# Row sums of squares on ScalarE and an uncentred multiply, in place of VectorE's statistics, in every row tile of the layer norm

## The diff under test

In all row tiles ScalarE squares the product, scaled so that the row sum is the mean of squares (`sum_squares`, between ScalarE's `split_ctx` and its `modulation`); the squares themselves go into `soma`, whose contents have been used by then. GpSimd makes the inverse deviation out of that. VectorE multiplies the product by gamma without subtracting a mean, and waits for ScalarE's sum of a row tile before it does so. VectorE's `modulation` in `norm` comes after `finish(0)`; before, it came ahead of it.

```diff
+            def sum_squares(n, rows=KT):
+                need(act, sg_raw, n * KT + KT)
+                for j in range(rows):
+                    need(act, ln_rstd, n * KT)
+                    need(act, o_mm, n * KT + j + 1)
+                    act.activation(soma[:, j], psA[:, j], ACT.Square, scale=E ** -0.5, accum_out=mean_sq[:, j:j + 1])\
+                       .then_inc(ln_squared, 1)
...
             def soma_act(n, late_mod=False):
                 need(act, sg_raw, n * KT)
+                need(act, ln_squared, n * KT)
...
             def step(n, b_next, boundary=False, before_last=False):    # ScalarE
                 hidden(n + 1)
                 split_ctx(n + 1, (2, 3))
+                sum_squares(n)
                 modulation(n + 1)
...
             def last_step(n):                                          # ScalarE
                 last_gates(n)
                 temporal_gates(n, last=True)
+                sum_squares(n, KT - 1)
...
             def inv_std(n, rows=KT):                                   # GpSimd
                 need(pool, result, n * KT)
                 for j in range(rows):
-                    need(pool, ln_mv, n * KT + j + 1)
-                    pool.tensor_tensor(veps[:, j:j + 1], mv[:, j, 1:2], eps[:], ALU.add).then_inc(ln_eps, 1)
+                    need(pool, ln_squared, n * KT + j + 1)
+                    pool.tensor_tensor(veps[:, j:j + 1], mean_sq[:, j:j + 1], eps[:], ALU.add).then_inc(ln_eps, 1)
...
             def norm(n, last=False, first=False):                      # VectorE
-                def stats_of(j):
-                    need(dve, o_mm, n * KT + j + 1)
-                    dve.bn_stats(stats[:, j], psA[:, j]).then_inc(ln_stats, 1)
-                def aggregate(j):
-                    dve.bn_aggr(mv[:, j], stats[:, j]).then_inc(ln_mv, 1)
-                def centre(j):
-                    need(dve, ln_mv, n * KT + j + 1)
-                    stt(normed[:, j % 2], psA[:, j], mv[:, j, 0:1], gamma_b[:], ALU.subtract, ALU.mult)\
-                        .then_inc(ln_centred, 1)
+                def scale(j):
+                    need(dve, ln_squared, n * KT + j + 1)
+                    if j >= 2:
+                        need(dve, result, n * KT + j - 1)
+                    dve.tensor_tensor(normed[:, j % 2], psA[:, j], gamma_b[:], ALU.mult).then_inc(ln_scaled, 1)
...
                 if last:
-                    for j in range(KT - 1):
-                        stats_of(j)
-                        dve.wait_ge(ln_stats, n * KT + j + 1)
-                        aggregate(j)
-                        if j >= 1:
-                            finish(j - 1)
-                        if j == 2:
-                            dve.wait_ge(result, n * KT + j - 1)
-                        centre(j)
-                        if j == 2:
-                            finish(j)
+                    scale(0)
+                    scale(1)
+                    finish(0)
+                    scale(2)
+                    finish(1)
                     j = KT - 1
                     dve.wait_ge(result, n * KT + j - 1)
                     for h, (bank, some) in enumerate(last_halves):
                         dve.wait_ge(last_squared, h + 1)
                         dve.tensor_tensor(normed[:, j % 2, some], bank, gamma_b[:, some], ALU.mult).then_inc(last_scaled, 1)
+                        if h == 0:
+                            finish(j - 1)
...
-                stats_of(0)
-                for j in range(1, KT):
-                    if j == 2 and not first:
-                        modulation(n + 1)
-                    need(dve, ln_stats, n * KT + j)
-                    stats_of(j)
-                    aggregate(j - 1)
-                    if j >= 3:
-                        need(dve, result, n * KT + j - 2)
-                    centre(j - 1)
-                    if j == 2:
-                        finish(0)
-                need(dve, ln_stats, n * KT + KT)
-                finish(1)
-                aggregate(KT - 1)
-                need(dve, result, n * KT + 2)
-                centre(KT - 1)
+                scale(0)
+                scale(1)
+                finish(0)
+                if not first:
+                    modulation(n + 1)
+                scale(2)
+                finish(1)
+                scale(3)
                 finish(2)
                 finish(3)
```

More of the change, by code:

```diff
@@ L123, in build @@
         tr_last = sb("tr_last", [P, D, KT])
-        stats = sb("stats", [P, KT, 6])
-        mv = sb("mv", [P, KT, 2])
+        mean_sq = sb("mean_sq", [P, KT])
         veps = sb("veps", [P, KT])
@@ L170, in build @@
         turned, res_in, res_beta = sem("turned"), sem("res_in"), sem("res_beta")
-        ln_stats, ln_mv, ln_centred, ln_eps, ln_rstd, result = (
-            sem(f"ln_{n}") for n in ("stats", "mv", "centred", "eps", "rstd", "result"))
+        ln_squared, ln_scaled, ln_eps, ln_rstd, result = (
+            sem(f"ln_{n}") for n in ("squared", "scaled", "eps", "rstd", "result"))
         def need(eng, semaphore, count):
@@ L415, in gate_layer @@
                 for o in range(KT):
-                    need(pe, ln_centred, (n - 1) * KT + o + 1)
+                    need(pe, ln_scaled, (n - 1) * KT + o + 1)
                     gate_of_y(o)
@@ L465, in last_soma_layer @@
             def last_soma_layer(n):
-                pe.wait_ge(ln_centred, n * KT)
+                pe.wait_ge(ln_scaled, n * KT)
                 for o in range(KT):
@@ L766, in last_gates @@
                 act.wait_ge(sg_raw, n * KT)
+                act.wait_ge(ln_squared, n * KT)
                 soma_chunk(0)
@@ L811, in first_step @@
                 split_ctx(1, (2, 3))
+                sum_squares(0)
                 soma_act(1, late_mod=True)
@@ L838, in last_step @@
                 temporal_gates(n, last=True)
+                sum_squares(n, KT - 1)
                 for h, (bank, some) in enumerate(last_halves):
                     act.wait_ge(o_mm, n * KT + KT + h)
-                    act.activation(soma[:, 0, some], bank, ACT.Square, scale=E ** -0.5, accum_out=squares[:, h:h + 1])\
+                    act.activation(soma[:, KT - 1, some], bank, ACT.Square, scale=E ** -0.5, accum_out=squares[:, h:h + 1])\
                        .then_inc(last_squared, 1)
@@ L1157, in norm @@
             def norm(n, last=False, first=False):
-                def stats_of(j):
-                    need(dve, o_mm, n * KT + j + 1)
-                    dve.bn_stats(stats[:, j], psA[:, j]).then_inc(ln_stats, 1)
-                def aggregate(j):
-                    dve.bn_aggr(mv[:, j], stats[:, j]).then_inc(ln_mv, 1)
-                def centre(j):
-                    need(dve, ln_mv, n * KT + j + 1)
-                    stt(normed[:, j % 2], psA[:, j], mv[:, j, 0:1], gamma_b[:], ALU.subtract, ALU.mult)\
-                        .then_inc(ln_centred, 1)
+                def scale(j):
[3 more added lines that the diff above has]
+                    dve.tensor_tensor(normed[:, j % 2], psA[:, j], gamma_b[:], ALU.mult).then_inc(ln_scaled, 1)
                 def finish(j):
-                    need(dve, ln_centred, n * KT + j + 1)
+                    need(dve, ln_scaled, n * KT + j + 1)
                     if last:
```

## The computation

```python
x = x + subject_layer(x)                        # (2, 2048, 512)
gate_in = concatenate([x, causal_ema(x, tau_ctx)], -1)
gated = x * sigmoid(gate_in @ Wg.T + bg)
mod = 0.5 + sigmoid(gelu(x @ Wn1.T + bn1) @ Wn2.T + bn2)
temporal = blend of causal_ema(gated * mod[d], tau[d]), d = 0, 1
gate = sigmoid(temporal @ Wtemp.T + btemp)
soma = gelu(x @ Wsoma.T + bsoma)
out = (soma * gate) @ Wout.T
mu, var = out.mean(-1), out.var(-1)
x = x + (out - mu) / sqrt(var + 1e-05) * gamma + beta
```

## Where the time went without the edit

| | |
|---|---|
| time, median of 3 runs | 560.99 us (560.98 to 561.09) |
| profiled execution: its own time | 560.62 us |
| its span in the profile | 558.4 us |
| granted TensorE clock, mean | 0.999 |
| busy: TensorE | 553.0 us (99%) |
| busy: VectorE | 489.2 us (88%) |
| busy: ScalarE | 227.2 us (41%) |
| busy: GpSimd | 76.8 us (14%) |
| chain that ended last | TensorE 99% of the span |

### Profiler output for the unedited kernel

One profiled execution on the slowest core, in us unless ns is written; L12 is line 12 of the kernel. 1 busy time (PEld: TensorE's weight loads), 2 busy tenths in 40 slices (PEclk: granted clock), 3 DMA queues, 4 the chain that ended last, 5 costly groups with the idle time before them and its releaser, 6 DMA issues.

```text
span 558.4 us, 7059 instructions
## 1 busy us (share of the span) xinstructions
PE 553.0 (99%) x2450; PEld 458.3 (82%) x2450; DVE 489.2 (88%) x746; ACT 227.2 (41%) x383; POOL 76.8 (14%) x101
## 2 busy tenths in 40 slices
PE   9999999999999999999999999999999999999996
PEld 7888888888888888888888888888888888888885
DVE  6799999898998979899897996979969799699976
ACT  6886544213533135341444115441163421623251
POOL 0000023100240004200052000520005100051002
PEclk9999999999999999999999999999999999999999
DMA  7843120413013400243002240021400311005102
GB/s 239 277 135 87 38 76 0 138 27 102 0 40 113 113 0 0 75 150 98 16 1 90 62 113 1 1 113 38 113 0 0 114 38 39 0 1 151 39 0 75
DMA packets 32634, 37.86 MB, mean 68 GB/s; under 512 B 2770, under 2 KB 19666, under 8 KB 32610
## 3 DMA queue, kind: packets, MB, share of 16 engines
q1 hardware_dynamic: 32178, 37.14, 22.1%
q10 hardware_dynamic: 432, 0.41, 0.2%
HBM read 20.73 MB, written 8.42 MB: 52 GB/s over the span
## 4 chain that ended last, share of the span: by engine, by line
PE 99%; POOLq 0%; ACT 0%; DVE 0%; DVEq 0%; issue 0%; POOL 0%
PE psA L324 15%; PE psA L323 15%; PE psA L325 15%; PE psB L325 12%; PE psB L323 12%; PE psB L324 12%; PE psA L500 5%; PE psA L499 5%; PE psA L503 5%; PE psA L587 1%; PE psB L347 1%; PE psB L348 0%; PE psA L531 0%; PE psB L351 0%; PE psA L528 0%; PE psA L527 0%
## 5 line engine op out<-in xcount | busy, mean ns | idle before, releaser
L913 POOL TENSOR_TENSOR res<-res,beta_b 128x512 f32<-128x512 f32 x28 | 51.3, 1863 | 384.7 <-DVE xs_sgs L956 384.7
L1098 DVE TENSOR_TENSOR_SCAN tr<-decay,tr_last,tr 128x512 f32<-128x512 f32 x64 | 78.5, 1269 | 0.0
L712 ACT ACTIVATE cts<-tr 128x512 fp32r<-128x512 f32 x32 | 20.3, 633 | 97.0 <-DVE tr L1105 96.8
L956 DVE TENSOR_TENSOR cts<-tr,cts 128x512 fp32r<-128x512 f32 x64 | 50.5, 792 | 5.6 <-ACT cts L712 5.6
L1034 DVE TENSOR_TENSOR_SCAN tr<-decay,ctx_last,y 128x512 f32<-128x512 f32 x32 | 53.4, 1709 | 0.0
L737 ACT ACTIVATE th<-psA,half_b 128x512 f32<-128x512 f32 x24 | 16.5, 689 | 80.3 <-PE psA L325 80.3
L953 DVE SCALAR_TENSOR_TENSOR tr<-th,blend,mod 128x512 f32<-128x512 f32 x64 | 45.3, 749 | 1.1
L325 PE MATMUL psB<-xs_sgs,wl 128*128 128x512 f32 x116 | 45.1, 389 | 0.0
L323 PE MATMUL psB<-xs_sgs,wl 128*128 128x512 f32 x116 | 45.1, 389 | 0.0
L324 PE MATMUL psB<-xs_sgs,wl 128*128 128x512 f32 x116 | 45.1, 389 | 0.0
L323 PE MATMUL psB<-ys,wsoma 128*128 128x512 f32 x112 | 43.6, 389 | 0.0
(11 more groups left out here) (211 smaller groups left out, 1263.7 us busy)
## 6 DMA issues: line engine op xcount, KB each, us to landing
res<-normed SPq DMA_DIRECT2D x64, 128.0 KB, 2.7
out<-res SPq DMA_DIRECT2D x31, 256.0 KB, 2.0
xraw<-in_x_t SPq DMA_DIRECT2D x7, 1024.0 KB, 5.4
mod<-mod_rows SPq DMA_DIRECT2D x8, 512.0 KB, 3.4
res<-in_w_g SPq DMA_DIRECT2D x4, 256.0 KB, 4.7
res<-in_w_temp SPq DMA_DIRECT2D x4, 256.0 KB, 3.6
xraw<-in_w_out SPq DMA_DIRECT2D x4, 256.0 KB, 3.6
xraw<-in_w_subj SPq DMA_DIRECT2D x1, 1024.0 KB, 5.3
```

The costliest lines, as they stand in the source:

```text
L712: act.activation(cts[:, tr_slot(c), HI], tr0[:, c % 2], ACT.Copy).then_inc(bl_hi, 1)
L913: pool.tensor_tensor(res[:, j], res[:, j], beta_b[:], ALU.add).then_inc(res_beta, 1)
L956: return dve.tensor_tensor(dst, a, bits(hi), ALU.subtract)
L1098: dve.tensor_tensor_scan(buf, decay[:, 1 + d:2 + d].to_broadcast([P, N]), buf, tr_last[:, d, c:c + 1], ALU.mult, ALU.add).then_inc(trace, 1)
```

## Forecast, written ahead of the run

The prediction took TensorE to bound the kernel, so 26.6 us off VectorE would gain nothing, and no TensorE wait was expected from the added work. Its terms summed to about 0: 561.0 us, 8 times in 10 between 560.4 and 561.9.

## Timing with the edit

Run time stayed within half a per cent, up by 0.3%.

| | before | after |
|---|---|---|
| median of 10 runs | 560.88 us (560.32 to 561.44) | 562.37 us (562.15 to 563.69) |
| ratio, 95% interval | | 1.003 (1.002 to 1.004) |
| span of the profiled execution | 558.4 us | 560.3 us |
| busy: VectorE | 489.2 us | 463.4 us |
| busy: ScalarE | 227.2 us | 245.6 us |

The kernel became 1.5 us slower (0.27%), although VectorE was relieved of 25.8 us.

What follows compares the result with a forecast made beforehand.

Steps and rivals of the forecast that it cites:

- what bounds the kernel: Whole kernel: TensorE bounds it, busy 553.0 of 558.4 us; VectorE's time counts only where TensorE would wait or behind the last matmul.
- The tail behind the last matmul: End of kernel: the chain stays as it is; VectorE's new order ahead of it ends at about 555.0, before 555.39.
- I expect no TensorE wait from either: Soma layer: multiplies done 4 to 6 us into 10.9 us; gelus delayed up to 3.6 us, first needed after 5.9 us.
- The square itself: ScalarE's added square of 512 columns: estimated at about 0.9 us with its accumulator read.
- The multiplies: VectorE's four multiplies after the output layer: done some 4 to 6 us into TensorE's 10.9 us of soma layer.
- The rival: Modulation: factor's DRAM trip starts 1 to 2 us later; a 2.5 us delay gives about 562.2 us; no separate chance given.
- Slower by over 0.2%: Whole kernel's time: the outcome of a loss over 0.2%, given a chance of 11%.

## Afterwards

### Why the prediction was wrong

The prediction said 561.0 us, within 0.2% at 83%, and 560.4 to 561.9 us as the range; measured were 562.37 against 560.88 us before.

**The main cause.** In step 0 (the first of eight time tiles), four squares (0.57 us from one to the next) stand ahead of ScalarE's first gelu of the soma layer. Its end moves from 92.99 to 95.56 us, and TensorE, which must not overwrite the gelu's source before, waits 1.55 us, once in the whole run. Two runs show that this is all of it, to within half a us: with the first gelu put ahead of the squares in step 0 alone, and everything else left as changed, the kernel took 560.67 us against 560.7 before (ratio 0.9999, 0.999 to 1.0008); with the old kernel, its statistics kept, and four unused squares added at that place in step 0, it took 563.0 us with the same wait of 1.5 us (the surplus over the 562.4 us of the changed kernel is not in that wait; the profiled execution was already 0.9 us behind at 16 us).

**Right: what bounds the kernel.** TensorE is busy 99% of the span, and the prediction said that VectorE's time doesn't count as long as TensorE doesn't wait for it. VectorE lost 25.8 us of work; the time gained by that is nothing, as the 560.67 us of the kernel with the first gelu put ahead show, which keeps that relief. The tail behind the last matmul, forecast as unchanged, is 4.8 us in both traces.

**The step that failed: "I expect no TensorE wait from either".** "Either" are the multiplies of VectorE that free psA and the gelus of ScalarE that free psB. The prediction reckoned that the squares delay ScalarE's gelus by up to 3.6 us and that TensorE needs the first gelu 5.9 us after the output layer, and, without saying so, let the squares begin when the output layer ends. It did not ask when ScalarE gets there. In steps 1 to 5, the others with this layer, that holds: in step 1 the squares begin at 157.17, 0.9 us before the output layer's last matmul starts (158.07), and the first gelu then waits for TensorE, not the other way round (1.57 us in each of these steps). The timeline of ScalarE in step 1 of the changed kernel:

```profile
157.17 0.58 ACT L695 ACTIVATE soma<-psA 128x512 f32<-128x512 f32 x1
...
159.60 0.59 ACT L681 ACTIVATE h<-psB 2x512 f32<-2x512 f32 x1
161.76 0.69 ACT L703 ACTIVATE soma<-psB,vec 128x512 f32<-128x512 f32 x1 [1.57 <-PE psB L324]
```

In step 0 the order on VectorE is another: both pairs of context scans come behind the soma gate, while in later steps the first pair is done ahead of it. ScalarE's last context split, which waits for the last scan (0.55 us in step 0), therefore ends there only about 4.5 us after the output layer (92.4 against 87.9 us; the output layer's end is taken as 93.84 - 5.9), and of the 5.9 us only 0.85 were free behind the gelu. Four squares need 2.5. The square itself had been overestimated (0.9 us, for which the prediction names no row; it measured 0.593 with 0.204 for the read of its sum, overlapped to 0.57 from one to the next). With the right start and that size the sum would have been 92.39 + 2.48 + 0.69 = 95.56 against 93.84, a wait of 1.7 us. The multiplies, forecast to be done 4 to 6 us into the soma layer, were late in step 0 too: the last ended at 101.06 us, 12.6 us after that layer's start at 88.46. That cost nothing, since the gate layer overwrites its row tile only at 117.50.

**The rival's time was near, its mechanism wrong.** The prediction named a slower end at about 562.2 us, by a later modulation that would delay the last tile's final trace (VectorE's last input to TensorE's temporal layer). The trace refutes it: there VectorE does wait 0.90 us for the factor's trip through DRAM, but it had come earlier by more.

```profile
511.07 1.41 DVE L966 SCALAR_TENSOR_TENSOR tr<-th,blend,mod 128x512 f32<-128x512 f32 x2 [0.90 <-DMA mod<-mod_rows]
```

The final trace was ready at 536.83 and its first matmul started at 540.46, 3.6 us to spare against 1.4 before. TensorE's own delay is not the reason: with the first gelu put ahead, and so without the wait in step 0, it is 3.8 us (535.02 and 538.86).

**The chances.** Slower by over 0.2% had 11%. A loss of 0.2% is 1.1 us here, so that a single wait in one of eight steps is enough; the shares of busy time (ScalarE 41%) and a table of waits that holds nothing said nothing of how near to a wait each step was.

### What to carry to other kernels

An engine's spare time is no measure of what can be put on it: what counts is the spare time ahead of the next instruction that another engine waits for. ScalarE worked in the order of its program: the first gelu's product was complete at 91.3 us, and the gelu still started at 94.87, behind the squares. "Nobody waits" says that this slack isn't negative, not that it is large; read it where the added work stands, as the consumer's start less the producer's end, and in every form of the step, above all the first, which often has an order of its own (here 0.85 us between the first gelu's end and TensorE's need in step 0, while in step 1 the gelu itself waits for TensorE). Where the added work isn't urgent itself, put it behind the awaited instruction: the same four squares cost 1.5 us ahead of the first gelu and nothing behind it.

### What the runs showed of the hardware

A wait of TensorE can cost more than its length. With a wait of 1.5 us the granted clock stayed at 1.00 in the stretches behind it (in the changed kernel, and in the kernel before with four unused squares ahead of that gelu), and little came on top of it: in the changed kernel the 24 matmuls behind the wait took 5.57 us (95.61 to 101.18), 0.13 more than before. With eight unused squares at the same place of the old kernel the wait was 3.77 us, and behind it TensorE was granted 0.50 of its clock, the 1.2 GHz level, from 99.3 to 101.3 us and was back at 1.00, 2.4 GHz, by 102.3; that cost 1.74 us more for the same 24 matmuls. The Trainium skill, "TensorE: Matmul & The Clock Gate", section "What's actually happening", says that the gate lets half of the clock's pulses through to an array that has been idle and all of them to a busy one; the trace agrees, with 0.50 behind the long wait.

A square of 128x512 out of PSUM with its row sum is cheaper on ScalarE than its two records suggest: 593 ns and 204 ns for the read of the sum, but 0.57 us from one to the next when they follow each other.
